# Feed-forward 1: an expert's first products in 16-bit parts, two experts ahead; tail: output product in 16-bit parts, sums shared by three engines

## The chip, the cores and the metric

The kernel runs on one core of one Trainium2 chip. The time is that of the whole launch on the device in microseconds (us). The parts of the core are called here TensorE (PE in the rows; PEld is its weight load), VectorE (DVE), ScalarE (ACT), GpSimd (POOL) and SyncE (SP), which issues most DMAs. Everything is ordered by semaphores that the kernel sets and waits for by hand; each engine runs its own instructions in order.

## The reference

Four layers act on x (1024 tokens x 128), each with a layer norm in front and a residual addition behind. `ctx` has 6404 rows.

```python
x = x + L0_xattn(layernorm(x), ctx, ctx, mask)     # 16 heads of width 8
x = x + L0_ffn(layernorm(x))                       # feed-forward 1
x = x + L1_xattn(layernorm(x), ctx)                # 16 heads of width 64, output product Wo
x = x + L1_ffn(layernorm(x))                       # feed-forward 2

# L0_ffn: 16 experts, 4 of them per token
xn = xf * rsqrt(mean(xf*xf) + EPS) * norm_scale
gates = softmax(top_4(xn @ wg + bg))
h = einsum('th,ehd->etd', xn, w1) + b1
a, b = min(h[..., ::2], 7), clip(h[..., 1::2], -7, 7)
y = einsum('eti,eih->eth', a * sigmoid(1.702 * a) * (b + 1), w2) + b2
return xf + einsum('eth,te->th', y, gate_full)

# L1_xattn, end:  out.reshape(b, n, 1024) @ Wo + bo
# L1_ffn: 8 experts, 2 per token
gate = softmax(x @ Wg); top_w = top_2(gate) / sum
out = sum over the chosen experts of (x @ We[e]) * top_w
```

## The kernel before, in words

The four layers are four stages in time. All tokens are in SBUF throughout: `xres` holds the residual as 8 tiles of 128 tokens (QT = 8). Every expert is computed for every token, with a gate of zero where it isn't chosen. PSUM holds two tensors: `S` (two halves of 128x1024) and `A`, which under the name `T4` is four banks of 128x512.

**Feed-forward 1.** SyncE loads an expert's weights (its two halves of w1, w2 and the biases) into one of four buffers `ewb`; the load of expert e waits until the second products of expert e-4 are done (`y_ready`). GpSimd makes a small tensor from the biases (`nbias`, L565). TensorE's `expert_h(e)` (L1103) multiplies both halves of w1 by the transposed tokens `fT` in 32-bit, 128x512 at a time, into the two halves of `S`; `h_read` tells it that ScalarE has read both halves of the expert before. ScalarE's `expert_act(e)` reads half a (L740), half b (L742), then takes the sigmoid (L747) and a second clip (L749). VectorE's `expert_s(e)` (L1650, L1656) multiplies these into `fs`; TensorE's `expert_y(e)` (L1113) multiplies `fs` by w2 into `T4`; VectorE's `expert_add(e)` (L1665) adds the 8 tiles with their gates to `xres`. The order on TensorE is h(0), h(1), y(0), the transposes of the gates, h(2), the bias product (gates times b2, L1120), y(1), and then h(e+1), y(e) from e = 2. On VectorE it is s(0), then s(e+1), add(e), with one more addition of the bias product after add(0). ScalarE copies the gates (L753) between its two reads and the sigmoid of expert 1, and makes the 16-bit high part of the next stage's weights (L764) after expert 3.

**Attention 2** is one loop of 408 groups (8 pairs of heads x 51 tiles of keys) with its products in 16-bit parts: a value is held as a high and a low 16-bit part, and a product is made of high x high, low x high and high x low (`split_product`, L838 to L840; for the values L1153 to L1155).

**Tail.** The attention's output `o1` is transposed in 8 chunks of 128 columns (L1224), 8 transposes each, alternately into the halves of `S`; ScalarE copies each (L820). After the last copy TensorE makes the output product with Wo in 32-bit (L1230, 64 products of 128x128, each of two passes). VectorE adds it and the bias `bo` to `xres` (L1767, L1768), then come the layer norm, the transposes, the gate logits (L1237) and the gate (two softmax passes with ranks). TensorE makes for each of the 8 token tiles the products with all 8 experts, 128x1024 (L1246), into one of four places `M4`, and the place is free again when VectorE has added that tile (`ex1_added`). VectorE adds for a pair of tiles 8 experts each, gate times product (L1795). One DMA stores the whole of `xres`.

Of the kernel before, what the change touches and what calls it, by code (L numbers as in the profile page):

```python
# [24 lines left out]
P = 128  # L25
# [85 lines left out]
def build(nc, x, ctx, ctx_t, mask, consts, mask_sel, w0, b0, bv0, norm_scale, wg0, bg0, ew0, b2,  # L111
          ln1, w1, wo, bo, wg1, we1, out):
    with ExitStack() as stack:
# [113 lines left out]
        halves0 = r.take(QT * E0 * E0, BF16)  # L227
        assert r.at <= W1_AT
# [7 lines left out]
        wos = r.take(8 * D).rearrange("p (c n) -> p c n", c=8)  # L236
        we1s = r.take(E1 * D)
        bo1 = r.take(D)
        wg1s = r.take(E1)
        probs_c = r.take(2 * SQ)  # L240
        assert r.at <= w1f_at + 2 * H * P + H * D1
# [15 lines left out]
        o1 = r.take(QT * H * D1).rearrange("p (t n) -> p t n", t=QT)  # L257
        assert r.at <= W1_AT, r.at
        probs1 = [probs[:, :, :].rearrange("p b n -> p (b n)"), probs_b, probs_c, probs_d]
        plow1 = [xhat[:, :, :].rearrange("p t d -> p (t d)").bitcast(F16), plow_b]  # L260
        oT = arena[:, 0:8 * SQ].rearrange("p (c n) -> p c n", c=8)
# [69 lines left out]
        ld_end = sem("ld_end")  # L331
        stored = sem("stored")
# [97 lines left out]
        h_ready = sem("h_ready")  # L430
        nb_ready = sem("nb_ready")
# [11 lines left out]
        oT_copied = sem("oT_copied")  # L443
        proj_ready = sem("proj_ready")
        ex1_ready = sem("ex1_ready")
        ex1_added = sem("ex1_added")
        out_ready = sem("out_ready")
# [64 lines left out]
        def _(sp):  # L512
# [22 lines left out]
            for dst, src in ((wos, wo), (we1s, we1), (bo1, bo), (wg1s, wg1)):  # L535
                sp.dma_start(dst, src).then_inc(ld_end, 16)
            sp.wait_ge(out_ready, 1)
            sp.dma_start(out.rearrange("(t p) d -> p t d", p=P), xres[:, :, :]).then_inc(stored, 16)
            sp.wait_ge(stored, 16)

        @block.gpsimd
        def _(pool):
# [20 lines left out]
            for e in range(E0):  # L563
                pool.wait_ge(ld_ew[e % EWBUF], 16 * (e // EWBUF + 1))
                nc.gpsimd.tensor_scalar(nbias[:, e % EWBUF, :], ewb[:, e % EWBUF, 3 * P:3 * P + 2], -1.0, LIMIT,  # L565
                                        ALU.mult, ALU.add).then_inc(nb_ready, 1)

# [5 lines left out]
        def _(act):  # L573
# [157 lines left out]
            nc.scalar.copy(fT, S[:, 0, :]).then_inc(hatT_copied, 1)  # L731

            def expert_act(e, between=None):
# [6 lines left out]
                nc.scalar.activation(fa[j], S[:, 0, :], ACT.Relu, bias=nbias[:, e % EWBUF, 0:1], scale=-1.0)\  # L740
                    .then_inc(a_ready, 1)
                nc.scalar.activation(fb[j], S[:, 1, :], ACT.Relu, bias=nbias[:, e % EWBUF, 1:2], scale=-1.0)\  # L742
# [1149 lines left out]
```

## Time and profile before

| | us |
|---|---|
| median of three runs | 2062.62 (2060.72 to 2063.04) |
| the profiled execution | 2058.7 |
| its span, first to last instruction | 2056.4 |
| TensorE busy in the span | 1843.0 (90%) |
| VectorE busy | 1791.5 (87%) |
| ScalarE busy | 1628.3 (79%) |
| GpSimd busy | 34.2 (2%) |

The shares are means over stages with different limits. In the rows further down, a line of the timeline gives the start, the duration, the engine, the line of the kernel, the operation, output <- input with partitions x elements and type, the count of merged instructions, and in brackets the engine's idle time before it and what ended it. A 32-bit product stands in the trace as two instructions (passes). The ends of TensorE's products are modelled, so the distance between two starts tells more than a duration. A duration of merged instructions runs from the first start to the last end.

### The profile page before, as it was taken

Reading aid. Unit: us, or ns where it says so; the run is one execution under the profiler, and the core shown is the slowest. Engines: PE = TensorE matmul, PEld = TensorE weight load, DVE = VectorE, ACT = ScalarE, POOL = GpSimd, SP = SyncE. Lnnn points to the kernel's source line nnn. Section 1 sums busy time; section 2 is a strip of 40 time slices with the busy share of each in tenths; the row PEclk is TensorE's granted clock in tenths of the full one; section 3 lists DMA queues with packets and bytes.
Section 4 is the critical chain, followed back from the end, with each engine's and each line's share of the span. In section 5 each row is a group of like instructions: output and inputs, shape, how many; then the busy total and the mean of one; then the engine's idle time right before and its main releaser. Section 6 shows DMA issues by size and latency. Waiting matters only on the chain.

```text
span 2056.4 us, 62891 instructions
## 1 busy us (share of the span) xinstructions
PE 1843.0 (90%) x28767; PEld 1095.6 (53%) x28767; DVE 1791.5 (87%) x1815; ACT 1628.3 (79%) x1683; POOL 34.2 (2%) x51
## 2 busy tenths in 40 slices
PE   2778888858879999999999999999999999999986
PEld 1312222225546666666666666666666666666663
DVE  7988888556789999999989999998999999999955
ACT  2846666746669899898989999898999888999960
POOL 1300000000000000000000000000000000000000
PEclk8889999979989999999999999999999999999997
DMA  5000000021000000000000000000000000000000
GB/s 160 1 1 1 1 1 1 1 50 28 20 23 3 2 3 2 3 2 3 3 2 3 3 2 3 2 3 3 3 3 2 2 3 2 3 2 3 3 2 11
DMA packets 12553, 18.79 MB, mean 9 GB/s; under 512 B 5362, under 2 KB 10004, under 8 KB 12156
## 3 DMA queue, kind: packets, MB, share of 16 engines
q1 hardware_dynamic: 11736, 13.89, 2.3%
q8 instruction: 229, 3.75, 0.8%
q10 hardware_dynamic: 548, 0.83, 0.1%
q14 instruction: 40, 0.33, 0.1%
HBM read 14.19 MB, written 0.52 MB: 7 GB/s over the span
## 4 chain that ended last, share of the span: by engine, by line
PE 61%; DVE 23%; ACT 10%; issue 4%; DMA 1%; ACTq 0%; POOL 0%; POOLq 0%; DVEq 0%
PE S L1179 20%; PE A L1196 9%; PE A L1200 7%; PE A L1198 7%; PE A L917 4%; DVE probs L1400 4%; PE A L953 4%; DVE xhat L1736 4%; DVE arena L1733 4%; ACT arena L802 3%; ACT arena L807 3%; DVE arena L1716 2%; DVE arena L1728 2%; PE S L1103 1%; PE A L1153 1%
## 5 line engine op out<-in xcount | busy, mean ns | idle before, releaser
L1179 PE MATMUL S<-arena 64*128 64x512 f16 x4896 | 600.9, 378 | 2.4 <-DVE arena L1716 1.4
L1733 DVE SCALAR_TENSOR_TENSOR arena<-arena 128x2048 f16<-128x2048 f32 x204 | 467.6, 2292 | 79.0 <-ACT arena L807 79.0
L1196 PEld LDWEIGHTS A<-arena 128*128 128x128 bf16 x4896 | 443.0, 98 | 140.5 <-issue 89.6
L1196 PE MATMUL A<-arena 128*128 128x65 f16 x4896 | 479.5, 193 | 10.0 <-DVE xhat L1736 6.4
L1198 PE MATMUL A<-arena 128*128 128x64 f16 x4896 | 476.7, 192 | 0.0
L802 ACT ACTIVATE arena<-S 128x1024 f32<-128x1024 f32 x408 | 396.2, 1024 | 92.7 <-PE S L1179 92.6
L1198 PEld LDWEIGHTS A<-arena 128*128 128x128 bf16 x4896 | 447.7, 98 | 0.0
L807 ACT ACTIVATE arena<-arena 128x2048 f32<-128x2048 f32 x204 | 390.1, 1912 | 6.5
L1179 PEld LDWEIGHTS S<-arena 64*128 64x128 f16 x4896 | 200.5, 94 | 268.3 <-issue 44.5
L1200 PE MATMUL A<-arena 128*128 128x65 f16 x3264 | 317.1, 194 | 0.0
L1200 PE MATMUL A<-arena,xhat 128*128 128x65 f16 x3264 | 317.0, 194 | 0.0
L1200 PEld LDWEIGHTS A<-arena 128*128 128x128 f16 x3264 | 298.3, 97 | 0.0
L1200 PEld LDWEIGHTS A<-arena,xhat 128*128 128x128 f16 x3264 | 298.2, 97 | 0.0
L648 ACT ACTIVATE arena<-S 128x1024 f32<-128x1024 f32 x208 | 200.6, 1022 | 110.9 <-PE S L940 110.9
L1400 DVE TENSOR_REDUCE probs<-A 128x2 f32<-128x832 f32 (+1 forms) x312 | 246.6, 820 | 36.0 <-PE A L917 29.0
L1736 DVE TENSOR_TENSOR xhat<-probs 128x2048 f16<-128x2048 f32 x102 | 233.8, 2292 | 3.5
L1736 DVE TENSOR_TENSOR xhat<-arena 128x2048 f16<-128x2048 f32 x102 | 233.8, 2292 | 3.5
L804 ACT ACTIVATE probs<-S 128x1024 f32<-128x1024 f32 x204 | 196.6, 1019 | 1.7 <-PE S L1179 1.7
L804 ACT ACTIVATE arena<-S 128x1024 f32<-128x1024 f32 x204 | 196.6, 1020 | 0.0
L1196 PEld LDWEIGHTS A<-arena,probs 128*128 128x128 bf16 x1632 | 147.7, 98 | 48.4 <-DVE xhat L1736 30.5
L917 PE MATMUL A<-arena 128*128 128x416 f16 x480 | 136.5, 357 | 36.6 <-DVE probs L1400 32.4
L1196 PE MATMUL A<-arena,probs 128*128 128x65 f16 x1632 | 159.8, 193 | 4.5 <-DVE xhat L1736 3.8
(239 smaller groups left out, 2400.8 us busy)
## 6 DMA issues: line engine op xcount, KB each, us to landing
arena<-in_ctx_t SPq DMA_DIRECT2D x1, 3328.0 KB, 14.9
arena<-in_ew SPq DMA_DIRECT2D x16, 193.0 KB, 2.4
arena<-in_w SPq DMA_DIRECT2D x1, 1024.0 KB, 8.5
probs<-in_w ACTq DMA_DIRECT2D x1, 576.0 KB, 4.3
xres<-in_x SPq DMA_DIRECT2D x1, 512.0 KB, 6.0
arena<-in_w SPq DMA_DIRECT2D x1, 512.0 KB, 8.8
arena<-in_wo SPq DMA_DIRECT2D x1, 512.0 KB, 3.5
arena<-in_we SPq DMA_DIRECT2D x1, 512.0 KB, 4.4
```

Source lines behind the costliest of these rows:

```text
L648: nc.scalar.activation(wp[:, k % PBUF, :], S[:, half, :], ACT.Exp, scale=1.0 / SCORE)\
L802: nc.scalar.activation(dst, S[:, half, :], ACT.Relu, bias=CLIP, scale=-scale).then_inc(s_read, 1)
L804: nc.scalar.activation(dst, S[:, half, :], ACT.Exp, bias=SHIFT1, scale=scale).then_inc(s_read, 1)
L807: nc.scalar.activation(probs1[g % PROBS], probs1[g % PROBS], ACT.Exp, bias=CLIP + SHIFT1, scale=-1.0).then_inc(relu_exp, 1)
L917: last = nc.tensor.matmul(o[:, i - at, 0:WCK], wqz[:, n // 2 % QZ, j, P * q:P * (q + 1)], wks[:, n // 2, WCK * kc:WCK * (kc + 1)], start=T ...
L1179: last = nc.tensor.matmul(S4[:, 2 * half + a, :], k[rows, keys], q[rows, p % 2, n], start=(i == 0), stop=(i == 2))
L1196: nc.tensor.matmul(o, p_hi, v1[:, t, a, D1:VW], start=(t == 0 and q % 3 == 0 and a == 0), stop=False, skip_group_check=True)
L1198: nc.tensor.matmul(o[:, 0:D1], p_hi, v1[:, t, a, 0:D1], start=False, stop=False, skip_group_check=True)
L1200: last = nc.tensor.matmul(o, plow1[g % 2][:, at:at + P], v1[:, t, a, D1:VW], start=False, stop=(t == KT - 1), skip_group_check=True)
L1400: nc.vector.tensor_reduce(wmp[:, n % 2, at:at + banks], src, AX.X, ALU.max).then_inc(ring_free, 1)
L1733: nc.vector.scalar_tensor_tensor(out=plow1[g % 2], in0=w, scalar=EXP_LO, in1=hi, op0=ALU.max, op1=ALU.subtract).then_inc(low_done, 1)
L1736: nc.vector.tensor_tensor(plow1[g % 2], w, hi, ALU.subtract).then_inc(low_done, 1)
```

## The change

In feed-forward 1 the first products are made from 16-bit parts. GpSimd scales w1 of each expert by SW = 256 in place, casts it to `ew_hi` and subtracts to `ew_lo`; ScalarE makes `fT_hi`, VectorE `fT_lo`. TensorE waits for the split instead of for the load, gives ScalarE each half as it is done and takes each half back as it was read. h runs two experts ahead of y instead of one.

In the tail, ScalarE's copy makes the high part of the transposed output and VectorE subtracts the low part; GpSimd splits Wo long before. The product runs chunk by chunk, with the transposes of the chunk after next behind it. The bias `bo` is added to `xres` inside the attention loop. In the expert sums VectorE adds experts 0 to 3; ScalarE multiplies experts 4 to 7 by their gates into `ex_part` (space for two tiles), GpSimd sums these four, and VectorE adds the sum. The store is cut into two halves of four tiles.

```diff
@@ GpSimd, for each expert, behind nbias @@
+                step(nc.gpsimd.tensor_scalar(ewb[:, b, 0:2 * P], ewb[:, b, 0:2 * P], SW, None, ALU.mult))
+                step(nc.gpsimd.tensor_copy(ew_hi[:, b, :], ewb[:, b, 0:2 * P]))
+                nc.gpsimd.tensor_tensor(ew_lo[:, b, :], ewb[:, b, 0:2 * P], ew_hi[:, b, :], ALU.subtract)\
+                    .then_inc(ew_split, 1)
+            pool.wait_ge(ld_end, 64)
+            step(nc.gpsimd.tensor_scalar(wos, wos, SW, None, ALU.mult))
+            step(nc.gpsimd.tensor_copy(hi, wos))
+            nc.gpsimd.tensor_tensor(lo, wos, hi, ALU.subtract).then_inc(wo_split, 1)
+            for t in range(QT):
+                pool.wait_ge(part_ready, t + 1)
+                z = ex_part[:, t % 2, :, :]
+                step(nc.gpsimd.tensor_tensor(z[:, 0:2, :], z[:, 0:2, :], z[:, 2:4, :], ALU.add))
+                nc.gpsimd.tensor_tensor(z[:, 0, :], z[:, 0, :], z[:, 1, :], ALU.add).then_inc(part_summed, 1)
@@ ScalarE @@
+            act.wait_ge(cn_done, KC)
+            nc.scalar.copy(fT_hi, S[:, 0, :]).then_inc(fT_hi_ready, 1)
-                act.wait_ge(h_ready, e + 1)
+                act.wait_ge(h_ready, 2 * e + 1)
...
+                act.wait_ge(h_ready, 2 * e + 2)
...
-                nc.scalar.copy(oT[:, c, :], S[:, c % 2, :]).then_inc(oT_copied, 1)
+                nc.scalar.copy(oT_hi[:, c, :], S[:, c % 2, :]).then_inc(oT_copied, 1)
...
+            act.wait_ge(gates1_ready, 1)
+            for t in range(QT):
+                act.wait_ge(ex1_ready, t + 1)
+                if t >= 2:
+                    act.wait_ge(ex1_added, t - 1)
+                for i in range(4):
+                    last = nc.scalar.mul(ex_part[:, t % 2, i, :], M4[t % 4][:, 1, i * P:(i + 1) * P],
+                                         gate1[:, t, 4 + i:5 + i])
+                last.then_inc(part_ready, 1)
@@ TensorE, expert_h(e) @@
-                pe.wait_ge(ld_ew[b], 16 * (e // EWBUF + 1))
-                if e:
-                    pe.wait_ge(h_read, e)
+                pe.wait_ge(ew_split, e + 1)
                 for ab in range(2):
+                    if e:
+                        pe.wait_ge((a_ready, h_read)[ab], e)
...
-                        last = nc.tensor.matmul(S[:, ab, n], ewb[:, b, ab * P:(ab + 1) * P], fT[:, n],
-                                                start=True, stop=True)
-                last.then_inc(h_ready, 1)
+                        last = split_product(S[:, ab, n], ew_hi[:, b, w], ew_lo[:, b, w], fT_hi[:, n], fT_lo[:, n])
+                    last.then_inc(h_ready, 1)
...
+            pe.wait_ge(fT_split, 1)
             expert_h(0)
             expert_h(1)
+            expert_h(2)
             expert_y(0)
...
-            expert_h(2)
+            expert_h(3)
             bias_product()
             expert_y(1)
             for e in range(2, E0):
-                if e + 1 < E0:
-                    expert_h(e + 1)
+                if e + 2 < E0:
+                    expert_h(e + 2)
                 expert_y(e)
@@ TensorE, tail @@
+            out_transposes(0)
+            out_transposes(1)
+            pe.wait_ge(wo_split, 1)
+            for c in range(8):
+                pe.wait_ge(oT_copied, c + 1)
+                pe.wait_ge(oT_low, c + 1)
+                for t in range(QT):
+                    o = T4[:, t // 4, (t % 4) * P:(t % 4 + 1) * P]
+                    tile = slice(t * P, (t + 1) * P)
+                    nc.tensor.matmul(o, oT_hi[:, c, tile], wo_hi[:, c, :], start=(c == 0 and t % 4 == 0), stop=False,
+                                     skip_group_check=True)
+                    nc.tensor.matmul(o, oT_hi[:, c, tile], wo_lo[:, c, :], start=False, stop=False,
+                                     skip_group_check=True)
+                    last = nc.tensor.matmul(o, oT_lo[:, c, tile], wo_hi[:, c, :], start=False, stop=(c == 7),
+                                            skip_group_check=True)
+                if c + 2 < 8:
+                    out_transposes(c + 2)
@@ VectorE @@
+            dve.wait_ge(fT_hi_ready, 1)
+            nc.vector.tensor_tensor(fT_lo, fT, fT_hi, ALU.subtract).then_inc(fT_split, 1)
...
+                if g == KT + 1:
+                    dve.wait_ge(ld_end, 64)
+                    step(nc.vector.tensor_tensor(xres[:, :, :], xres[:, :, :],
+                                                 bo1.unsqueeze(1).to_broadcast([P, QT, D]), ALU.add))
...
+            for c in range(8):
+                dve.wait_ge(oT_copied, c + 1)
+                nc.vector.tensor_tensor(oT_lo[:, c, :], S[:, c % 2, :], oT_hi[:, c, :], ALU.subtract).then_inc(oT_low, 1)
             dve.wait_ge(proj_ready, 1)
-            dve.wait_ge(ld_end, 64)
-            step(nc.vector.tensor_tensor(xres[:, :, :], xres[:, :, :], y8, ALU.add))
-            step(nc.vector.tensor_tensor(xres[:, :, :], xres[:, :, :], bo1.unsqueeze(1).to_broadcast([P, QT, D]),
-                                         ALU.add))
+            step(nc.vector.scalar_tensor_tensor(out=xres[:, :, :], in0=y8, scalar=1.0 / (SA * SW), in1=xres[:, :, :],
+                                                op0=ALU.mult, op1=ALU.add))
...
-                for e in range(E1):
+                for e in range(E1 // 2):
...
+                for t in (t2, t2 + 1):
+                    dve.wait_ge(dve_step, added[t])
+                    dve.wait_ge(part_summed, t + 1)
+                    nc.vector.tensor_tensor(xres[:, t, :], xres[:, t, :], ex_part[:, t % 2, 0, :], ALU.add)\
+                        .then_inc(ex1_added, 1)
```

## Rows read from the trace of the kernel before

**Rows 1.** Busy time by stretch: TensorE, weight loads, VectorE, ScalarE, GpSimd, clock, DMA, GB/s.
```profile
490.00:540.00 50.00, 44.92 (x195) 27.33 (x196) 36.59 (x81) 33.89 (x35) 2.21 (x8) 1.00 0.14 36
```
**Rows 2.** Timeline of one steady expert of feed-forward 1.
```profile
542.49 1.11 ACT L740 ACTIVATE arena<-S,small 128x1024 f32<-128x1024 f32 x1 [2.02 <-issue]
...
544.75 3.67 PE L1103 MATMUL S<-arena 128*128 128x512 f32 x8 [0.57 <-ACT arena L742]
...
545.58 1.23 DVE L1650 SCALAR_TENSOR_TENSOR arena<-arena 128x1024 f32<-128x1024 f32 x1 [1.47 <-ACT arena L747]
...
547.98 2.15 DVE L1665 SCALAR_TENSOR_TENSOR xres<-A,small,xres 128x128 f32<-128x128 f32 x8
...
548.26 1.95 PE L1113 MATMUL A<-arena 128*128 128x128 f32 x16
548.51 1.11 ACT L740 ACTIVATE arena<-S,small 128x1024 f32<-128x1024 f32 x1 [2.02 <-issue]
```
**Rows 3.** Timeline of the tail, and ScalarE's one 128x128 step.
```profile
449.49 0.31 ACT L758 ACTIVATE small<-small 128x128 f32<-128x128 f32 x1 [3.49 <-DVE small L1634]
...
1988.03 1.97 PE L1224 MATMUL S<-cst,arena 128*128 128x128 f32 x16 [2.01 <-DVE arena L1752]
1989.16 1.93 ACT L820 COPY arena<-S 128x1024 f32<-128x1024 f32 x2 [7.16 <-PE S L1224]
...
1997.82 14.53 PE L1230 MATMUL A<-arena 128*128 128x128 f32 x128 [1.19 <-ACT arena L820]
2013.64 1.23 DVE L1768 TENSOR_TENSOR xres<-xres,arena 128x1024 f32<-128x1024 f32 x1
...
2033.20 3.60 PE L1246 MATMUL A<-arena 128*128 128x512 f32 x8
2034.78 4.23 DVE L1795 SCALAR_TENSOR_TENSOR xres<-S,small,xres 128x128 f32<-128x128 f32 x16
...
2052.67 0.07 DVE L1805 MEMSET small<- 128x8 f32 x1
```
**Rows 4.** Timeline of TensorE: 16-bit products, and 32-bit passes among 16-bit ones.
```profile
396.28 1.07 PE L953 MATMUL A<-arena 128*32 128x512 f32 x8
397.28 0.91 PE L940 MATMUL S<-arena 32*128 32x512 f16 x4
...
582.98 0.38 PE L840 MATMUL A<-cn_lo,arena 128*128 128x512 f16 x1
...
583.19 0.22 PE L1153 MATMUL A<-arena,cn_hi 128*128 128x128 f16 x1
...
583.86 0.38 PE L838 MATMUL A<-cn_hi,arena 128*128 128x512 f16 x1
```
**Rows 5.** GpSimd's groups (count | busy, mean ns), one line's durations, one instruction.
```profile
L561 POOL TENSOR_TENSOR cn_lo<-arena,cn_hi 128x512 f16<-128x512 f32 x13 | 15.0, 1154 | 1.0
L559 POOL CAST cn_hi<-arena 128x512 f16<-128x512 f32 x13 | 7.9, 609 | 74.2 <-ACT arena L598 74.2
...
L565 POOL TENSOR_SCALAR small<-arena x16: 191/196/723, 436.4 to 540.6; 128x2 f32<-128x2 f32 x16
...
491.94 0.72 POOL L565 TENSOR_SCALAR small<-arena 128x2 f32<-128x2 f32 x1 [5.81 <-DMA arena<-in_ew]
```
**Rows 6.** DMA issues: queue, operation, count, KB each, median us from issue to landing.
```profile
arena<-in_ew SPq DMA_DIRECT2D x16, 193.0 KB, 2.4
out_x<-xres SPq DMA_DIRECT2D x1, 512.0 KB, 3.2
```
**Rows 7.** Timeline of the start of feed-forward 1, and s(4).
```profile
448.25 5.36 PE L1103 MATMUL S<-arena 128*128 128x512 f32 x8
...
466.52 1.01 ACT L753 ACTIVATE arena<-A 16x1024 f32<-16x1024 f32 x1 [4.66 <-PE A L1129]
...
469.85 2.05 PE L1120 MATMUL A<-arena 16*128 16x128 f32 x16
...
491.39 1.23 DVE L1650 SCALAR_TENSOR_TENSOR arena<-arena 128x1024 f32<-128x1024 f32 x1 [2.00 <-ACT arena L747]
```

More of the change, by code:

```diff
@@ L227, in build @@
         halves0 = r.take(QT * E0 * E0, BF16)
+        fT_hi = r.take(SQ, F16)
+        fT_lo = r.take(SQ, F16)
+        ew_hi = r.take(EWBUF * 2 * P, F16).rearrange("p (b n) -> p b n", b=EWBUF)
+        ew_lo = r.take(EWBUF * 2 * P, F16).rearrange("p (b n) -> p b n", b=EWBUF)
         assert r.at <= W1_AT
@@ L257, in build @@
         o1 = r.take(QT * H * D1).rearrange("p (t n) -> p t n", t=QT)
+        bo1 = r.take(D)
+        wg1s = r.take(E1)
         assert r.at <= W1_AT, r.at
@@ L260, in build @@
         plow1 = [xhat[:, :, :].rearrange("p t d -> p (t d)").bitcast(F16), plow_b]
-        oT = arena[:, 0:8 * SQ].rearrange("p (c n) -> p c n", c=8)
+        oT_hi, oT_lo = (arena[:, i * 4 * SQ:(i + 1) * 4 * SQ].bitcast(F16).rearrange("p (c n) -> p c n", c=8)
+                        for i in range(2))
+        ex_part = o1[:, 0:1, 0:2 * 4 * D].rearrange("p t (b i d) -> p (t b) i d", b=2, i=4)
         def pair_weights(w, which, p):
@@ L430, in build @@
         h_ready = sem("h_ready")
+        ew_split = sem("ew_split")
+        fT_hi_ready = sem("fT_hi_ready")
+        fT_split = sem("fT_split")
         nb_ready = sem("nb_ready")
@@ L1217, in _, with out_transposes @@
                 pv1(g)
-            pe.wait_ge(acc_read, 3 * PAIRS)
-            for c in range(8):
+            def out_transposes(c):
                 if c >= 2:
                     pe.wait_ge(oT_copied, c - 1)
+                    pe.wait_ge(oT_low, c - 1)
                 for t in range(QT):
@@ L1225, in _ @@
                 last.then_inc(oT_ready, 1)
-            pe.wait_ge(ld_end, 64)
-            pe.wait_ge(oT_copied, 8)
-            for t in range(QT):
-                for c in range(8):
-                    last = nc.tensor.matmul(T4[:, t // 4, (t % 4) * P:(t % 4 + 1) * P], oT[:, c, t * P:(t + 1) * P],
-                                            wos[:, c, :], start=(c == 0), stop=(c == 7))
+            pe.wait_ge(acc_read, 3 * PAIRS)
+            out_transposes(0)
[15 more added lines that the diff above has]
+                    out_transposes(c + 2)
             last.then_inc(proj_ready, 1)
@@ L1794, in _ @@
                             dve.wait_ge(dve_step, added[t])
-                        last = nc.vector.scalar_tensor_tensor(
-                            out=xres[:, t, :], in0=M4[t % 4][:, e // 4, (e % 4) * P:(e % 4 + 1) * P],
-                            scalar=gate1[:, t, e:e + 1], in1=xres[:, t, :], op0=ALU.mult, op1=ALU.add)
-                        if e < E1 - 1:
-                            last.then_inc(dve_step, 1)
-                            steps[0] += 1
-                            added[t] = steps[0]
-                        else:
-                            last.then_inc(ex1_added, 1)
+                        nc.vector.scalar_tensor_tensor(
+                            out=xres[:, t, :], in0=M4[t % 4][:, 0, e * P:(e + 1) * P],
+                            scalar=gate1[:, t, e:e + 1], in1=xres[:, t, :], op0=ALU.mult, op1=ALU.add)\
+                            .then_inc(dve_step, 1)
+                        steps[0] += 1
+                        added[t] = steps[0]
+                for t in (t2, t2 + 1):
[3 more added lines that the diff above has]
+                        .then_inc(ex1_added, 1)
             dve.wait_ge(ex1_added, QT)
-            nc.vector.memset(rec, 0.0).then_inc(out_ready, 1)
 def kernel(**inputs):
```

34 lines of the change are left out of this document (22 added, 12 removed).

## The prediction

> **What bounds the kernel now.** I read the table of stretches first, then the timeline of one steady expert of feed-forward 1, then its start, then the timeline of the tail, and last the rows that can stand for operations that are not there yet. Neither edited stage is long: feed-forward 1 has 16 turns of some 6 us from 448 us on, the tail runs from 1988 us to the end of the span at 2056.4. The attention loop between them is not edited but for one addition.
>
> In the stretch 490 to 540 us TensorE is busy for 44.9 of 50 us at a granted clock of 1.00, VectorE for 36.6, ScalarE for 33.9, GpSimd for 2.2 [rows 1]. No engine is full, so a ring of waits sets the pace. The timeline of one expert shows it [rows 2]: ScalarE reads both halves of the first products (L740 at 542.49, L742 behind it), TensorE sits idle for 0.57 us until the second read ends and starts the next expert's first products at 544.75, and has issued them at 548.26, where the second products y begin; ScalarE's next read waits for just that. Two reads 2.26 + products 3.51 + 0.25 of hand-over make 6.02 us an expert (first read at 542.49, the next at 548.51). VectorE, with 2.40 us (s: 545.58 to 547.98) and 2.15 us (adds), has 1.47 us of idle in each turn. The store S is held by one expert at a time: that is the ring the change opens.
>
> In the tail the chain is plain: eight chunks of transposes with ScalarE's copies behind them (from 1988.03), then from 1997.82 the output product alone, 14.53 us, then two VectorE additions of 1.23 us, a layer norm, the gate, and the expert sums on VectorE alone from 2034.78 to 2052.67, then the store [rows 3].
>
> **Feed-forward 1, part by part.** *The products.* An expert's first products in 32-bit are 8 passes in 3.51 us; in 16-bit parts they are 12 of 128x512. One such product is followed by the next after 0.21 us [rows 4], so 12 x 0.214 = 2.57 us. y stays: the long 32-bit product took 14.53/128 = 0.1135 us a pass [rows 3], 16 passes 1.82 us. TensorE now switches between 32-bit and 16-bit twice an expert. Eight 32-bit passes that run four abreast take 2 x 0.44 = 0.88 us by the pass time 3.51/8, and the 16-bit pair behind them starts after 1.00 us [rows 4]: a switch costs 0 to 0.12 us; I take the upper end, 0.25 for both. TensorE needs 4.4 to 4.65 us an expert.
>
> *The ring.* Each half of S is now given back on its own and h runs two experts ahead, so TensorE no longer waits for ScalarE: ScalarE's four steps of at most 1.1 us [rows 2] fit within the turn. What is late next is VectorE, 2.40 + 2.15 = 4.55 us, level with TensorE.
>
> *GpSimd.* Per expert it gains a scaling, a cast and a subtraction of 128x256, and TensorE waits for the last of them instead of for the DMA. A cast of 128x512 took 0.61 us and a subtraction with a 16-bit output 1.15 us [rows 5]. At half the width I take 0.34 and 0.61; the scaling is not in the trace, it lies between the two, 0.34 to 0.61, and I take 0.34, the one-input row. With three hand-overs of 0.08 and the bias step of 0.2 this is 1.7 us. SP issues the load when y(e-4) is done and it lands 2.4 us later [rows 6]: L = 4.2 us from y(e-4) to the split weights of e. Between the two TensorE does h(e-1) and y(e-3), 4.4 us, so the load and the split are just covered. If they aren't, a turn becomes (L + 4.4)/2, since two experts pass per round; L = 5.5 gives 4.95 us. Behind the waiting product stands only y(e-2), and behind that VectorE's adds. SP has nothing else queued between these loads, and the tail's four loads keep their size and their place behind them.
>
> *GpSimd against VectorE.* GpSimd's bias step takes 0.2 us, but once 0.72: it began at 491.94 inside VectorE's s step (491.39, about 1.23 us long) and ended at 492.66, as that step ended [rows 5, 7]. So a GpSimd step may stand behind a VectorE step with two SBUF inputs, and then the reverse may hold too. The bounds are 0 and, with the subtraction and one short step in VectorE's way, 0.95 us a turn. VectorE's adds read PSUM and leave 2.15 us in which 1.7 us of GpSimd fit, so I take 0.3. The turn is then 4.55 + 0.3 = 4.85 us, bounds 4.55 and 5.5.
>
> The Trainium skill (SBUF — State Buffer, § Who interferes with whom) says that a VectorE instruction with two SBUF inputs and a GpSimd instruction that reads SBUF lock each other out for a whole instruction, whichever came first. The one long row agrees; if every step of the split met such a step, the time would be that of the third rival below.
>
> *The start.* h(0) begins at 448.25 [rows 7]; the added ScalarE copy and VectorE subtraction (1.0 and 1.2 us) lie under the gate logits. VectorE's gate work still comes ahead of s(0), so the copy of the gates still comes at 466.52 [rows 7]. But h(3) now stands ahead of the bias product and waits for ScalarE's read of expert 2: copy 1.0, two steps of expert 1 of about 1 each, read 1.1, so h(3) starts at 470.6; TensorE has been idle by then, and the first products of the stage took 5.36 against 3.67 us [rows 2, 7], so I give it 4.4 us, to 475.0; bias product 2.05 to 477.1; VectorE's addition 1.23 to 478.3; s(2) 2.4, adds 2.15, s(3) and adds 4.55: s(4) at 487.4. It was at 491.39: 4.0 us gained. Against it: the splits of experts 0 to 3, 4 x 1.3 us of GpSimd, now run at 436 to 444 us beside VectorE's norm, which the whole stage waits for; 0 to 3.5 us, I take 1.5.
>
> *Sum.* s(4) to s(15) are 11 turns, 66.2 us at 6.02, and 53.4 at 4.85: 12.8. With 4.0 - 1.5 that is **15.3 us**; bounds: 4.55 a turn and no delay 20, 5.5 a turn and 3.5 of delay 6.
>
> **Attention.** VectorE gets the addition of bo, 1.23 us, at the 53rd of 408 groups, and is nearly full there: 0 to 1.3 us, taken 0.6. GpSimd splits wo (128x1024; 2 x (0.61 + 0.61 + 1.15) = 4.7 us by [rows 5]) before the loop begins, under ScalarE's copies: 0, at most 1.
>
> **Tail, product.** Twelve 16-bit products of 128 columns stand between 583.19 and 583.86 [rows 4], 0.056 us each: 24 in a chunk 1.34 us, and 8 transposes take 1.97/2 = 0.98 [rows 3]. After the transposes of a chunk come ScalarE's copy (0.97), the added VectorE subtraction (1.22, by the addition of the same shape) and hand-overs of 0.3: 2.5 us before its product. Two chunks are in flight, so two take 1.34 + 0.98 + 2.5 + a switch, some 5.0: 2.5 a chunk, which TensorE alone would nearly need (2.32 to 2.57). The first product starts at 1988.03 + 0.98 + 2.5 = 1991.6, the eighth 17.5 later, the end is at 2010.4, or 2009.7 without switches; it was 1997.82 + 14.53 = 2012.35. Gain 2.2 us (bounds 0 and 3), and the addition of bo that went is another 1.25: **3.5**.
>
> **Tail, sums.** Now a pair of token tiles takes 16 VectorE steps in 4.23 us [rows 3], 0.264 each. After, from the gate's end (0): VectorE does 8 steps, 2.1 us. ScalarE does 4 multiplications per tile; a 128x128 one took 0.31 us [rows 3] with 0.25 between starts assumed: 1.05. GpSimd adds 128x256 and 128x128, by the subtraction row 0.61 + 0.36 + 0.1: 1.05. So tile 0 is added at 2.5, tile 1 (ScalarE to 2.15, GpSimd to 3.3) at 3.65. ScalarE's next tile waits for the buffer freed at 2.75, so tiles 2 and 3 are added at 6.1 and 6.5. TensorE's tiles 4 and 5 can start at 2.75 instead of 4.0, 1.8 us each by the 3.60 us of two tiles, and are done at 6.4; tiles 6 and 7 at 9.9. VectorE: third pair to 9.8, fourth to 12.75. It was 17.9. The store goes in halves, and the second half lands perhaps 0.6 us sooner than the whole (3.2 us) [rows 6]. 5.1 + 0.6 = 5.7; with a slow start of TensorE's tile 4, **5.5** (bounds 2 and 7).
>
> **Sum.** 15.3 + 3.5 + 5.5 - 0.6 = 23.7 us. The profiled execution took 2058.7 us (span 2056.4 and 2.3 around it), so it would be 2035.0; the median of the three runs shown is 2062.62, 3.9 above the profiled one, and the same gain there gives 2038.9, said as 2039.
>
> **Rivals.**
> 1. The likeliest, as above: 2039, own range 2030 to 2045.
> 2. GpSimd and VectorE take turns in feed-forward 1: each turn 5.5 us, 3 us lost at the start. 11 x 0.52 + 4 - 3 = 6.7, tail 9.0, less 0.6: 15.1, 2047.5. For it speaks the 0.72 us row; against it, the gap of 2.15 us in which VectorE reads PSUM.
> 3. The other side: the split is late for every expert. If each of the four GpSimd steps stands behind a VectorE step of 1.23 us, L = 2.4 + 1.7 + 4 x 1.23 = 9.0 and a turn is (9.0 + 4.4)/2 = 6.7, against 6.02: 7.5 lost over 11 turns, 3.5 at the start, 4.0 gained there; the tail's GpSimd sums suffer alike and keep only the 3.5 of the product, of which a late subtraction takes 2; 1.3 for bo. 2062.6 + 7.5 + 3.5 - 4.0 - 1.5 + 1.3 = 2069. It decides from L = 7.6 on. Against it: the median of the 16 bias steps is 0.196 us and the longest 0.723 [rows 5].
> 4. The tail gives its gain back: the new VectorE step per chunk and the passing from ScalarE to GpSimd to VectorE end up as long as what they replace (bounds 0 and 2, plus 1.25): 2039 + 9.0 - 3.25 = 2045.
> 5. The change doesn't do what it says: the split products are no faster than the 32-bit ones. Only the opened ring then helps: TensorE at 3.51 + 1.82 = 5.3 us a turn: 11 x 0.7 + 2.5 + tail 6.8 - 0.6 = 16.4, 2046. The rows of 0.21 us speak against it.
>
> **How the numbers follow.** Chances: 1: 0.62; 2: 0.17; 3: 0.04; 4: 0.11; 5: 0.03; within 0.2% by a mixture of 2 and 4: 0.03. A change of 0.2% (4.1 us) is about the least that a measurement of this kernel can tell. Faster 0.93, same 0.03, slower 0.04. The range that leaves out rival 3 and the thin ends of the others is 2029 to 2050.
>
> **What would show it.** In the profile after: first reads (L740 before) 4.85 us apart and no TensorE idle of 0.57 behind ScalarE; s(4) near 486 to 489 us; feed-forward's last add some 15 us earlier; GpSimd's steps of 0.3 to 0.6 us, mostly beside VectorE's adds; in the tail 2.5 us a chunk, the product's end 22.4 us behind the first transpose, and the sums 12.8 us long. It is wrong if turns are over 5.5 us, if TensorE waits for GpSimd in each of them, or if the tail's VectorE waits for GpSimd's sums by over 1 us a tile.

## The result, and the profile after

The kernel after takes 2055.41 us (median of 8 runs, 2052.63 to 2057.59) against 2060.9 (8 runs, 2058.13 to 2063.04): a ratio of 0.9973, interval 0.9963 to 0.9984. That is faster by 5.5 us, where 23.7 were forecast, and 5.4 us above the upper end of the range. The profiled execution took 2055.81 us, with a span of 2053.7.

The table of stretches of the kernel after (columns as in [rows 1]) shows that 490 to 540 us did not get fuller:

```profile
490.00:540.00 50.00, 40.86 (x224) 25.80 (x224) 36.11 (x83) 32.96 (x32) 30.03 (x33) 0.90 0.14 34
```

VectorE is as busy as before (36.1 against 36.6), so no more experts pass; GpSimd went from 2.2 to 30 us, and the granted clock from 1.00 to 0.90. The timeline of the kernel after, first the start, then a round of two experts and what follows the next one, then the tail:

```profile
446.61 1.01 ACT L765 COPY arena<-S 128x1024 f32<-128x1024 f32 x1 [6.57 <-PE S L879]
447.77 3.57 PE L1137 MATMUL A<-arena 128*128 128x16 f32 x16 [1.19 <-ACT arena L765]
...
467.79 1.01 ACT L790 ACTIVATE arena<-A 16x1024 f32<-16x1024 f32 x1 [6.29 <-PE A L1177]
471.84 0.58 PE L884 MATMUL S<-arena 128*128 128x512 f16 x1 [4.08 <-ACT arena L776]
477.04 2.14 PE L1166 MATMUL A<-arena 16*128 16x128 f32 x16
480.59 3.65 PE L1159 MATMUL A<-arena 128*128 128x128 f32 x16 [1.40 <-DVE xres L1742]
490.81 1.21 DVE L1714 SCALAR_TENSOR_TENSOR arena<-arena 128x1024 f32<-128x1024 f32 x1
...
509.82 2.16 DVE L1729 SCALAR_TENSOR_TENSOR xres<-A,small,xres 128x128 f32<-128x128 f32 x8 [3.76 <-PE A L1159]
511.90 1.22 DVE L1714 SCALAR_TENSOR_TENSOR arena<-arena 128x1024 f32<-128x1024 f32 x1
512.28 0.89 POOL L582 TENSOR_SCALAR small<-arena 128x2 f32<-128x2 f32 x1 [4.29 <-DMA arena<-in_ew]
513.15 1.23 DVE L1720 SCALAR_TENSOR_TENSOR arena<-arena 128x1024 f32<-128x1024 f32 x1
513.25 1.84 POOL L585 TENSOR_SCALAR arena<-arena 128x256 f32<-128x256 f32 x1
515.15 0.40 POOL L586 CAST arena<-arena 128x256 f16<-128x256 f32 x1
515.64 0.64 POOL L587 TENSOR_TENSOR arena<-arena 128x256 f16<-128x256 f32 x1
516.33 0.39 PE L884 MATMUL S<-arena 128*128 128x512 f16 x1 [2.17 <-POOL arena L587]
...
524.46 1.05 POOL L582 TENSOR_SCALAR small<-arena 128x2 f32<-128x2 f32 x1 [3.70 <-DMA arena<-in_ew]
...
525.60 0.85 POOL L585 TENSOR_SCALAR arena<-arena 128x256 f32<-128x256 f32 x1
...
527.69 0.39 PE L884 MATMUL S<-arena 128*128 128x512 f16 x1 [2.32 <-POOL arena L587]
...
528.66 0.63 PE L885 MATMUL S<-arena 128*128 128x512 f16 x1
529.09 0.63 PE L886 MATMUL S<-arena 128*128 128x512 f16 x1
...
559.90 1.21 DVE L1714 SCALAR_TENSOR_TENSOR arena<-arena 128x1024 f32<-128x1024 f32 x1
...
1992.72 3.63 PE L1273 MATMUL S<-cst,arena 128*128 128x128 f32 x16 [2.00 <-DVE arena L1816]
...
2015.39 1.23 DVE L1837 SCALAR_TENSOR_TENSOR xres<-A,xres 128x1024 f32<-128x1024 f32 x1 [1.68 <-PE A L1290]
...
2036.65 2.16 DVE L1865 SCALAR_TENSOR_TENSOR xres<-S,small,xres 128x128 f32<-128x128 f32 x8 [0.16 <-DVE small L1852]
...
2042.67 0.64 DVE L1874 TENSOR_TENSOR xres<-xres,arena 128x128 f32<-128x128 f32 x1
...
2043.80 0.29 DVE L1874 TENSOR_TENSOR xres<-xres,arena 128x128 f32<-128x128 f32 x1 [0.49 <-POOL arena L600]
...
2050.61 0.29 DVE L1874 TENSOR_TENSOR xres<-xres,arena 128x128 f32<-128x128 f32 x1 [0.49 <-POOL arena L600]
```

What to see there. An expert's y is done at 509.82, where VectorE's additions begin and SP issues the next load. The load lands at 512.28, and there GpSimd's four instructions start to stand behind VectorE's two steps s: the bias step takes 0.89 us and ends with the first (513.17), the scaling takes 1.84 and ends 0.7 behind the second. The cast and the subtraction, beside the additions from PSUM, take 0.40 and 0.64. TensorE gets its weights at 516.33, 6.5 us after y, and stood idle for 2.17. In ten of the eleven splits from 486 us on the scaling takes 1.83 to 1.84 us like this. The exception is the next round: its load lands 3.5 us after y (520.92 to 524.46), so only the bias step meets s, and the scaling, now beside the additions, takes 0.85; TensorE's wait is 2.32 us all the same. Behind that wait the 16-bit products soon follow each other at 0.43 us instead of 0.21 (528.66, 529.09): the lower level of the granted clock, 1.2 GHz.

From s(4) at 490.81 (491.39 before [rows 7]) to s(15) at 559.90, the same line 11 experts on, a turn is 69.09/11 = 6.28 us, against 6.02 [rows 2]. Cut into rounds of two experts, from the end of one waited-for y to the next (columns as in [rows 1]), the stage shows which rounds are the long ones:

```profile
484.30:497.05 12.75, 10.58 (x57) 6.49 (x56) 8.91 (x20) 7.02 (x7) 7.69 (x8) 0.87 0.12 32
497.05:509.82 12.77, 10.61 (x57) 6.69 (x56) 8.94 (x20) 8.34 (x9) 7.58 (x8) 0.87 0.12 31
509.82:520.92 11.10, 8.93 (x57) 6.06 (x56) 8.94 (x21) 8.14 (x9) 7.62 (x8) 1.00 0.14 36
520.92:533.97 13.05, 10.73 (x57) 6.55 (x57) 8.99 (x21) 8.24 (x9) 6.79 (x8) 0.87 0.13 32
533.97:545.05 11.08, 8.91 (x57) 6.04 (x56) 8.93 (x20) 8.23 (x9) 7.70 (x8) 1.00 0.14 36
545.05:557.83 12.78, 10.74 (x58) 6.70 (x59) 8.98 (x21) 8.24 (x9) 3.77 (x4) 0.87 0.07 17
```

Rounds take 11.1 us where the clock stays and 12.8 to 13.05 where it falls, which is four of the six.

GpSimd's groups by line, 436 to 566 us (count | busy, mean ns), and the waits of TensorE for the split in 480 to 566 (us, times, longest):

```profile
L585 POOL TENSOR_SCALAR arena<-arena 128x256 f32<-128x256 f32 x16 | 24.5, 1532 | 1.3
L582 POOL TENSOR_SCALAR small<-arena 128x2 f32<-128x2 f32 x16 | 11.4, 710 | 387.1 <-DMA arena<-in_ew 386.9
L587 POOL TENSOR_TENSOR arena<-arena 128x256 f16<-128x256 f32 x16 | 11.3, 708 | 1.4
L586 POOL CAST arena<-arena 128x256 f16<-128x256 f32 x16 | 6.8, 424 | 1.1
```

```profile
PE S L884 <- POOL arena L587: 13.0, 6, 2.3
```

Feed-forward 1 ends 2.8 us later than before (last addition 568.29 against 565.53). So the stage that was to give 15.3 us gave none, attention is 1.9 us longer, and what was gained came from the tail: its sums, 2034.78 to 2052.67 before [rows 3], run from 2036.65 to 2050.90.

### The profile page after: what moved, and what is told of

It is laid out like the page before. It is cut to its first block, busy times and chain, and to the rows that moved or that the text cites. A ratio compares the mean times of both kernels' runs of the same rounds, so it can differ in the third digit from the quotient of the medians.

```text
span 2053.7 us, 63261 instructions
## 1 busy us (share of the span) xinstructions
PE 1833.8 (89%) x28895; PEld 1087.7 (53%) x28895; DVE 1799.1 (88%) x1799; ACT 1639.5 (80%) x1716; POOL 99.6 (5%) x118
## 4 chain that ended last, share of the span: by engine, by line
PE 62%; DVE 23%; ACT 9%; issue 3%; DMA 1%; POOL 1%; ACTq 0%; POOLq 0%; DVEq 0%
PE S L1227 20%; PE A L1244 9%; PE A L1248 7%; PE A L1246 7%; PE A L963 4%; DVE probs L1462 4%; PE A L999 4%; DVE xhat L1800 4%; DVE arena L1797 4%; ACT arena L839 3%; ACT arena L844 3%; DVE arena L1780 2%; DVE arena L1792 2%; PE A L1201 1%; PE A L1159 1%
## 5 line engine op out<-in xcount | busy, mean ns | idle before, releaser
L1462 DVE TENSOR_REDUCE probs<-A 128x2 f32<-128x832 f32 (+1 forms) x312 | 246.6, 820 | 36.6 <-PE A L963 29.7
```

The source lines that it names most:

```text
L1462: nc.vector.tensor_reduce(wmp[:, n % 2, at:at + banks], src, AX.X, ALU.max).then_inc(ring_free, 1)
```

## The experiments

All were timed in three rounds beside the kernel before, whose median was 2061.13 in the first four, 2060.4 in the next four and 2060.34 in the last three. "After" is the changed kernel.

**The tail alone.** Feed-forward 1 as before, the tail and the addition of `bo` as after.

```diff
-                        last = split_product(S[:, ab, n], ew_hi[:, b, w], ew_lo[:, b, w], fT_hi[:, n], fT_lo[:, n])
+                        last = nc.tensor.matmul(S[:, ab, n], ewb[:, b, w], fT[:, n], start=True, stop=True)
...
-                if e + 2 < E0:
-                    expert_h(e + 2)
+                if e + 1 < E0:
+                    expert_h(e + 1)
...
```

> Feed-forward 1 as it was before the change (32-bit products, one expert ahead, no splits), the tail and the addition of bo as after. By the two traces the tail gave 6.6 us (1.7 for the product, 1.25 for the addition that moved, 2.8 for the sums, 0.9 for the store) and bo's place took 0.8: median 5 to 6 us below that of before, some 2055, the same as the whole change within 2 us. If the first part of the change gave something, this is slower than the whole change by that much.

Measured: 2052.26 us, ratio 0.9961 (0.9947 to 0.9975), a turn of 6.02 us. Without the feed-forward part the change gains 8.9 us by the medians (5 to 11 by the interval), and the feed-forward part, as made, costs some 3. (The expectation was 3 us too slow.)

**Weights all loaded at the start.** Sixteen buffers instead of four; GpSimd does the same splits, but never waits for a load behind y.

```diff
-EWBUF = 4
+EWBUF = 16
...
```

> Sixteen buffers for the experts' weights and their 16-bit parts instead of four, so that every load is issued at the start of feed-forward 1 and GpSimd's split no longer hangs on the second products of expert e-4. Theory (the split is late: load, then GpSimd's four steps, 6.5 us behind y(e-4)): TensorE no longer waits for GpSimd, a turn falls from 6.28 to 4.6 to 4.9 us, s(15) comes 15 to 18 us sooner, median about 2040. Rival A (GpSimd's amount of work, blocked by VectorE in every turn, is the bound): GpSimd stays the last engine, a turn stays at 5.5 or more, median 2047 to 2055. Rival B (the clock of TensorE falls because of the short 16-bit products): turns with half the clock stay, 5.5 us, median 2047 or more.

Measured: 2041.1 us, ratio 0.9907 (0.989 to 0.9923). The table of stretches of this kernel:

```profile
490.00:540.00 50.00, 50.00 (x319) 34.41 (x317) 49.62 (x115) 46.40 (x45) 0.00 (x0) 1.00 0.01 1
```

GpSimd has done all splits by 490 us, and the turn is 4.46 us: TensorE and VectorE both full, below the 4.85 forecast. The late split is what kept the ring slow. But s(4) comes at 495.84, 5.0 us later than in the kernel after: the splits now run beside VectorE's work at the start.

**No split in feed-forward 1; no scaling.** The first keeps the new order and the halves given back singly, with 32-bit products and without GpSimd's split. The second leaves out only GpSimd's scaling. In both, ScalarE's reads no longer divide by SW.

```diff
@@ no split @@
-                pe.wait_ge(ew_split, e + 1)
+                pe.wait_ge(ld_ew[b], 16 * (e // EWBUF + 1))
...
-                        last = split_product(S[:, ab, n], ew_hi[:, b, w], ew_lo[:, b, w], fT_hi[:, n], fT_lo[:, n])
+                        last = nc.tensor.matmul(S[:, ab, n], ewb[:, b, w], fT[:, n], start=True, stop=True)
@@ no scaling @@
-                step(nc.gpsimd.tensor_scalar(ewb[:, b, 0:2 * P], ewb[:, b, 0:2 * P], SW, None, ALU.mult))
...
```

> The changed kernel with the first products in 32-bit again and no split on GpSimd; the halves of S are still given back one by one and h is still two experts ahead. Theory (only the split is late): TensorE's own 3.51 + 1.82 us set the turn, 5.35 us, and the norm in front of the stage is 2.1 us shorter again; 11 turns of 6.28 - 5.35 and 2.1 make 12 us, median 2043. If it was something else in the opened ring (VectorE's order, the two halves), a turn stays at 6 us or more and the median at 2052 or above.

> The changed kernel without GpSimd's scaling of an expert's first weights by 256 (the cast and the subtraction take the weights as they are, so the low parts hold fewer bits). The scaling took 0.85 us alone and 1.84 behind VectorE, against the 0.34 of the prediction. Theory: the time from y(e-4) to the split falls from 6.5 to about 4.6 us, a turn to 4.7 to 5.1, median 2040 to 2043. Rival A (GpSimd blocked whatever it does): the bias step and the cast or subtraction then stand behind VectorE's two steps, L only falls to 5.7, a turn 5.5, median 2048.

Measured: 2040.5 us, ratio 0.99 (0.9884 to 0.9917), turn 5.22; and 2039.85 us, ratio 0.9901 (0.9885 to 0.9918), turn 5.14. Opening the ring with the old 32-bit products is worth 15 us over the kernel after, and one GpSimd instruction of 0.85 us fewer as much. But without the scaling the split is still late: 5.6 us behind y (492.63 to 498.21), not the 4.6 expected, as the cast now stands behind s (1.40 us for 0.40). TensorE's waits for it are down to 1.0 to 1.2 us a round, and the granted clock is 1.00 in 490 to 540 us, so a part of this gain is the clock's.

**The bias product first.** One line moved on TensorE.

```diff
-            expert_h(3)
             bias_product()
+            expert_h(3)
```

> The kernel after, with one line moved: TensorE issues the product of the gates with the biases ahead of expert 3's first product, not behind it. Theory: in the kernel after that bias product stands at 477.04 (469.85 before) because expert 3's first product ahead of it waits 4.08 us for ScalarE's read of expert 2, and ScalarE reads expert 2 only behind its copy of the gates; this is where the start's gain went. With the line moved the bias product begins at about 470, the second output product at 475 to 477 instead of 480.59, s(4) at 486 to 488 instead of 490.81, and the time is 3 to 4 us shorter, 2051.5 to 2052.5. Rival: s(4) is held by GpSimd's split of expert 4 and not by the order on TensorE, then s(4) stays at 490 to 491 and the time at 2055.

Measured: 2042.61 us, ratio 0.9927 (0.9907 to 0.9946): three times the gain expected. The four executions lie between 2040.37 and 2048.08 us; the profiled one took 2040.37, with a granted clock over the span of 0.970 against 0.966 in the one of 2048.08, so what follows is read where the clock fell least. From its timeline:

```profile
468.18 2.05 PE L1166 MATMUL A<-arena 16*128 16x128 f32 x16 [1.10 <-ACT arena L790]
...
475.39 2.02 PE L1159 MATMUL A<-arena 128*128 128x128 f32 x16
...
484.27 1.23 DVE L1714 SCALAR_TENSOR_TENSOR arena<-arena 128x1024 f32<-128x1024 f32 x1 [0.19 <-ACT arena L784]
```

and its stretch:

```profile
490.00:540.00 50.00, 40.27 (x250) 27.01 (x249) 41.38 (x94) 37.06 (x36) 34.06 (x36) 1.00 0.13 35
```

s(4) is 6.5 us earlier, more than expected (0.7 of it stood already at s(0)). The rest is in the turns: 5.62 instead of 6.28, though GpSimd's scaling is as long as in the kernel after (mean 1594 ns, 1532 there) and TensorE waits for the split 11 times, 12.1 us in all (6 times and 13.0 there). What differs is the clock, 1.00 instead of 0.90, and how the idle time is cut: after a first wait of 2.18 us, one of 1.63 to 1.76 and one of 0.23 to 0.36 in each round, instead of a single one of 2.0 to 2.3. That asked for the next one.

**The idle time filled.** Eight more 16-bit products ahead of TensorE's wait for the split of every second expert, into the bank that the expert's own product overwrites.

```diff
+                if e >= 5 and e % 2:
+                    pe.wait_ge(a_ready, e)
+                    for i in range(8):
+                        nc.tensor.matmul(S[:, 0, 0:512], ew_hi[:, (e - 1) % EWBUF, 0:P], fT_hi[:, 0:512],
+                                         start=True, stop=True)
                 pe.wait_ge(ew_split, e + 1)
```

> The kernel after with eight more 16-bit products on TensorE (1.7 us, written to the bank that the expert's own product overwrites) ahead of the wait for the split of experts 5, 7, 9, ... 15, where the kernel after leaves TensorE idle for 2.2 us. Theory: in the kernel after the clock falls to half behind such an idle time, in every second round of two experts, and that, not the late split alone, makes 0.7 us of the turn; in the kernel with the bias product first the split is as late, the clock stays whole, and a turn is 5.62. With the idle time filled the granted clock in 490 to 540 is 1.00 instead of 0.90, a turn is 5.5 to 5.7 instead of 6.28, and the time is 6 to 8 us shorter, 2047 to 2049. Rival: the clock falls whatever TensorE does in these gaps, or the added products delay what follows: the turn stays at 6.2 to 6.5 and the time at 2055 to 2058.

Measured: 2046.66 us, ratio 0.9932 (0.9915 to 0.9948), 8.75 us less than the kernel after, with work added whose result nobody reads.

```profile
490.00:540.00 50.00, 48.77 (x290) 30.58 (x289) 39.58 (x90) 37.44 (x37) 33.84 (x36) 1.00 0.13 37
```

A turn is 5.64 us and every round 11.1: over 11 turns 7.0 us. The rest is not from the added products: s(4), at 489.11, is 1.7 us earlier than in the kernel after, and y(1) ahead of it began 1.7 us earlier (478.88 against 480.59), before the first added product at 486.74. The expectation put the fall of the clock in every second round; it is four of six. Of the 1.43 us by which the turn of the kernel after exceeds the forecast, 0.64 are the clock (6.28 - 5.64) and 0.79 the late split (5.64 - 4.85).

**The first splits later.** GpSimd's first split held until VectorE's norm is done.

```diff
+                if e == 0:
+                    pool.wait_ge(hat_ready, 2)
```

> The kernel after, with GpSimd's first split held until VectorE's norm of the tokens is done. Theory: the splits of experts 0 to 3, which stand beside the norm in the kernel after, are what made it longer (ScalarE's copy of the tokens' high parts at 446.61 instead of 443.69, of which 0.8 us came from before the norm): without them the gate logits begin at about 445.8 instead of 447.77, s(0) at 460.3 instead of 462.30, and the time is 1 to 2 us shorter, about 2054. Rival: the norm is longer for another reason (the high parts' copy on ScalarE, the tokens' low parts on VectorE), then the logits stay at 447.8 and the time at 2055.4 or above it, because the splits now come later.

Measured: 2055.71 us, ratio 0.9978 (0.9969 to 0.9988): no change. VectorE's rows of this kernel:

```profile
436.62 2.14 DVE L1355 TENSOR_SCALAR xhat<-xres,small 128x128 f32<-128x128 f32 x8
440.37 2.18 DVE L1659 SCALAR_TENSOR_TENSOR arena<-xhat,small,arena 128x128 f32<-128x128 f32 x8
450.23 4.28 DVE L1671 TENSOR_TENSOR arena<-small 128x256 bf16<-128x256 f32 x8
```

The mechanism was right: the two steps of the norm, 2.92 and 3.49 us in the kernel after, are back at 2.14 and 2.18, and the logits begin at 445.77 instead of 447.77. But the splits then met the ranking of the gates, 4.28 us instead of 2.76, and s(0) came only 0.5 us earlier. Moving them moved the cost.

**All together.** Sixteen buffers, no scaling, bias product first, first split held: the edits shown above, together.

```diff
-EWBUF = 4
+EWBUF = 16
...
-                step(nc.gpsimd.tensor_scalar(ewb[:, b, 0:2 * P], ewb[:, b, 0:2 * P], SW, None, ALU.mult))
+                if e == 0:
+                    pool.wait_ge(hat_ready, 2)
...
-            expert_h(3)
             bias_product()
+            expert_h(3)
```

> The kernel after with all 16 experts' weights loaded in buffers of their own, the scaling on GpSimd left out (the products of the unscaled parts), the first split held until the norm is done, and the bias product ahead of expert 3's first product. Theory: the split is never late, a turn is 4.46 us as with all weights loaded, and the start is no later than in the kernel after without its two faults: s(4) at 486 to 488, s(15) at 535 to 537, time 2031 to 2033. Rival: GpSimd's splits, which run ahead between 443 and 470, slow VectorE's gate work as they did with all weights loaded (s(4) at 495.84 there): s(4) at 491 to 493, time 2036 to 2038.

Measured: 2033.4 us, ratio 0.9871 (0.9855 to 0.9888). The time is nearer the theory's, but the trace, of an execution of 2035.43 us, is nearer the rival's: s(4) at 490.33, s(15) at 539.76. Splits that run ahead lengthen the ranking of the gates (4.28 us instead of 2.76) and so give back a part of what they save.

**The splits paced.** As the last, but the first four splits as in the kernel after, and from expert 4 on one an expert, once VectorE has done the step of four experts before; a second one keeps the scaling.

```diff
+                if e >= 4:
+                    pool.wait_ge(s_ready, e - 3)
```

> All 16 experts' weights loaded in buffers of their own, no scaling on GpSimd, the bias product ahead of expert 3's first product, the first four splits where the kernel after has them, and from expert 4 on one split an expert, begun when VectorE has done the step of four experts before (so it stands beside VectorE's additions from PSUM, not beside the ranking of the gates). Theory: GpSimd's splits cost only where they stand beside VectorE's work on SBUF at the start; paced, the start is that of the kernel with the bias product first (s(4) at 484.3) and the turn that of the kernels with all weights loaded (4.46 to 4.5 us): s(15) at 533 to 534, 6 us before the kernel with all weights loaded and no scaling, time 2026 to 2029. Rival: a split that begins only behind the step comes late again (bias 0.2, cast 0.4, subtraction 0.65 and hand-overs, against TensorE's products of two experts), turn 5 us or more, time 2033 or above.

> The same with the scaling kept, so that GpSimd does all that it does in the kernel after. Theory: what made the split late in the kernel after is that it begins 2.4 us (the load) after the output product and then waits for VectorE's two steps; with the weights there it has more than one turn, and the scaling (0.85 us) changes nothing: turn 4.46 to 4.6, time within 1 us of the paced kernel without scaling. Rival: GpSimd's four instructions (0.2 + 0.85 + 0.40 + 0.65 and hand-overs, 2.5 us) don't fit into the additions' 2.15 us, one of them meets VectorE's steps in each turn, and the turn is 4.8 to 5.2: time 4 to 8 us above it.

Measured: 2028.76 us, ratio 0.985 (0.9833 to 0.9866), the fastest of all and faster than both kernels of the case, with s(4) at 485.70 and a turn of 4.49; with the scaling 2032.13 us, ratio 0.9863 (0.9847 to 0.988), turn 4.70. Without scaling GpSimd's work falls beside the additions and is as short as alone:

```profile
501.82 2.15 DVE L1732 SCALAR_TENSOR_TENSOR xres<-A,small,xres 128x128 f32<-128x128 f32 x8
501.99 0.19 POOL L586 TENSOR_SCALAR small<-arena 128x2 f32<-128x2 f32 x1 [3.05 <-DVE arena L1723]
502.24 0.40 POOL L589 CAST arena<-arena 128x256 f16<-128x256 f32 x1
502.73 0.64 POOL L590 TENSOR_TENSOR arena<-arena 128x256 f16<-128x256 f32 x1
```

With it the subtraction is still running when VectorE's next step begins, and now it is VectorE that is held, 1.53 us instead of 1.21:

```profile
499.44 0.67 POOL L591 TENSOR_TENSOR arena<-arena 128x256 f16<-128x256 f32 x1
...
499.66 1.53 DVE L1718 SCALAR_TENSOR_TENSOR arena<-arena 128x1024 f32<-128x1024 f32 x1
```

Theory and rival each had a part: the split is no longer late, yet the scaling does cost, 0.21 us a turn and 3.4 us in all, less than the rival's 4 to 8. Placing the splits, with the ranking back at 2.76 us, brings 4.6 us over letting them run ahead.

**The tail without GpSimd's sums.**

```diff
-                step(nc.gpsimd.tensor_tensor(z[:, 0:2, :], z[:, 0:2, :], z[:, 2:4, :], ALU.add))
-                nc.gpsimd.tensor_tensor(z[:, 0, :], z[:, 0, :], z[:, 1, :], ALU.add).then_inc(part_summed, 1)
...
-                    dve.wait_ge(part_summed, t + 1)
+                    dve.wait_ge(part_ready, t + 1)
```

> The kernel after without GpSimd's two additions of a token tile's four scaled experts in the last sums: VectorE adds only the first of the four (three experts of eight are left out of the output). Theory: a pair of tiles takes 3.41 us because VectorE's addition takes 0.63 to 0.72 beside GpSimd's (0.29 alone) and waits 0.5 us for them; without them a pair takes 2.15 for its eight steps + 2 times 0.3 = 2.75 us, the sums are 4 times 0.65 = 2.6 us shorter, time 2052.8. Rival: ScalarE's two tiles (2.18 us) and its wait for VectorE (1.23 us) set the pair, whatever GpSimd does: pair stays at 3.2 to 3.4, time 2054.5 to 2055.4.

Measured: 2053.05 us, ratio 0.9968 (0.9955 to 0.998). VectorE's two additions of a pair then take 0.48 together:

```profile
2036.04 0.48 DVE L1869 TENSOR_TENSOR xres<-xres,arena 128x128 f32<-128x128 f32 x2
...
2036.44 2.15 DVE L1860 SCALAR_TENSOR_TENSOR xres<-A,small,xres 128x128 f32<-128x128 f32 x8
2038.51 0.48 DVE L1869 TENSOR_TENSOR xres<-xres,arena 128x128 f32<-128x128 f32 x2
...
2040.12 2.16 DVE L1860 SCALAR_TENSOR_TENSOR xres<-S,small,xres 128x128 f32<-128x128 f32 x8 [1.12 <-PE S L1303]
```

The first pair's steps repeat after 2.48 us (2033.96 to 2036.44), where 2.75 were expected; then TensorE's products become the wait (1.12 us) and a pair takes 3.4 to 3.7, no less than with GpSimd's sums (3.41). The sums are 12.1 us long instead of 14.25, and by the medians 2.4 us come out of it. The 2.6 expected were near by luck: the first pairs are shorter than thought, the later ones not shorter at all.

## Why the prediction missed, step by step

**The ring and the products: right.** The halves given back singly and two experts ahead took ScalarE out of the ring, 12 products stand 0.21 us apart, and TensorE and VectorE are level: 4.46 us a turn with all weights loaded, where 4.4 to 4.65 and 4.55 were worked out. The 0.3 added for GpSimd's contention is not seen once the splits are done ahead, or paced without the scaling; with it 0.21 are.

**GpSimd's split: the step that failed.** L was put at 4.2 us, just under the 4.4 that TensorE has other work for, and is 6.5 in the kernel after. Of the 2.3 between, 0.5 is the scaling: 0.85 us alone, above the bounds of 0.34 to 0.61, which came from rows of other operations. Some 1.7 is standing behind s: 0.7 in the bias step, 1.0 in the scaling. The prediction had the row for it, the bias step of 0.72 us [rows 5], and read the median of 0.196 as the rule. But that median is of a kernel whose load landed at another point of VectorE's turn; here it lands 2.4 us after y, just as VectorE ends the additions of 2.15 us that began with y, and so meets the two steps s, in all rounds but the one whose load landed 3.5 us after y and met only the second. The gap of 2.15 us was real and was over when the work arrived. The prediction's own formula holds: (6.5 + 4.4)/2 = 5.45, and the kernels with a late split and a whole clock take 5.62 and 5.64; without the scaling it gives (5.6 + 4.4)/2 = 5.0 for 5.14. What came is rival 3's mechanism, held at 0.04, at a smaller size. Rival 3 asked for L = 7.6 before it loses; two of its four steps stood behind s, not four.

The Trainium skill (SBUF — State Buffer, § Who interferes with whom) has a VectorE instruction with two SBUF inputs and a GpSimd instruction that reads SBUF lock each other out for a whole instruction, and whichever issues first blocks the other. Both sides stand in the rows: GpSimd's scaling 1.84 behind VectorE's step, VectorE's step 1.53 behind GpSimd's subtraction, and neither beside additions that read PSUM: there the same scaling took 0.85 (525.60) and the additions 2.15 to 2.16.

**The clock: not in the forecast of the turn.** TensorE was taken at the level of 1.00 [rows 1]. In the kernel after it falls behind the idle time that the late split makes, and the slower round costs 1.7 to 1.95 us more. This is 0.64 us of each turn, and it is why one stall made a stage slower which, at a whole clock, would have gone from 6.02 to 5.6.

**The start: the order right, its prices wrong.** h(3) was seen to wait for ScalarE and to hold up the bias product. It began at 471.84 (470.6 forecast) and took 5.2 us (4.4), again at the lower level after 4.08 us of idle, the bias product came 2 us later than forecast, and y(1) took 3.65 instead of 1.95: s(4) at 490.81, not 487.4 plus the 1.5. Of the gain of 4.0 less 1.5 in the sum, 0.6 came in this trace. Executions differ here by as much as that: in two kernels with the same code up to there, the one without GpSimd's sums and the filled one, s(4) is at 489.01 and 489.11, a gain of 2.3 to 2.4. So the sum for the start came out near, with errors both ways, and its share of the miss is not sharp. What the start could have given, one moved line shows: with it s(4) is at 484.27. The price of the splits beside the norm, 1.5 taken, was 2.1 (the norm's 0.8 and 1.3 us).

**Attention and tail: the right steps, three terms off by 0.6 to 1.3 us.** Forecast -0.6 + 3.5 + 5.5 = 8.4, measured alone 8.9 by the medians. The nearness is partly luck: the traces show 6.2 of it (spans 2056.4 and 2050.2), since the profiled execution of before was 2.2 us below its median of 2060.9. From the first transpose to VectorE's addition of the product it is 22.67 us after (24.35 before), and 1.25 of `bo` went: 2.9 for 3.5; the transposes took 3.63 instead of 1.97 us at the lower clock. The sums are 14.25 us long, not 12.8, since VectorE's addition takes 0.64 beside GpSimd's and 0.29 alone, and the second one waits 0.49; the store's end comes 0.9 sooner, not 0.6: 4.5 for 5.5. From feed-forward 1's last addition to the first transpose it is 1.9 us longer than before (1424.4 against 1422.5), where 0.6 was forecast; in all twelve kernels that have the change's attention it is 1423.8 to 1424.8. Which of the changes there costs it stays open.

By the spans (2056.4 and 2053.7) the gain is 2.7 us and the miss 21.0: 18.1 in feed-forward 1, 1.3 in attention, 1.6 in the tail. Of the 18.1, 11 turns of 1.43 make 15.7 (7.0 clock, 8.7 split) and the start 1.9 (0.6 gained in this trace, 2.5 forecast). The medians, with before's trace below its own, put the whole miss at 18.2.

## What to carry to other kernels

A helper engine's work has to be placed in time, not only counted: ask at which point of the other engine's turn its input arrives, and price it by the row that shows the collision, not by the median. Where a load, a split and a product stand in a row behind the release of a buffer, deeper buffers take the wait out of the turn (4.46 us, against 5.14 with a shorter split); but the work that they let loose has to be placed too, for at the start it cost as much as 5 us. And a stall on TensorE is priced twice, once as idle time and once as the clock that may fall behind it; here filling the idle time with products that nobody reads gained 7 us over 11 turns.

## What the runs showed of the hardware

In the kernel after the clock fell behind idle times of 2.17 us (490.78 and 503.55), 2.32 (527.69) and 2.04 (551.55), but not behind two others of 2.17 (516.33 and 540.47). In the profiled execution of the kernel with the bias product first it did not fall between 476 and 552 us, with one idle time of 2.18 and the later ones at most 1.76 until 539.41. What decides between them stays open; that the idle time is needed for it, the filled kernel shows (1.00 where its waits for the split are at most 0.44 us). GpSimd's scaling in 32-bit took 0.85 us for 128x256, twice its cast to 16-bit (0.40) and more than its subtraction (0.64).
